# Value and key tiles of 512 tokens side by side, fewer waits in the mixer slots, a fourth down-weight buffer

## What was changed

1. Order at the start: values of 512 tokens (tiles 0 to 3) and keys of the same 512 tokens (tiles 4 to 7) run side by side, then values of the other 512 tokens (tiles 8 to 11), then their keys. The first eight weight chunks go to buffers of their own, so the ring holds more.
2. State sums of the preceding tokens are put into other slots (from slot 15 on); the column of decays that each needs is loaded tile by tile, no longer for eight tiles at once.
3. In the mixer slots of the queries, waits that others imply are dropped; the query transposes wait once, for the later of their two inputs.
4. The first two residual tiles of the output projection are loaded ahead of the attention outputs of the second half.
5. Row transposes are cut into quarters of 8 and put between the matmuls of the last four projection tiles and of the first gate and up tile.
6. A fourth buffer for down weights; the last three chunks are waited for one by one.

```diff
-GROUPS = ([("K", 0, False), ("V", 0, False), ("K", 1, False), ("V", 1, False),
+GROUPS = ([("V", 0, False), ("K", 0, False), ("K", 1, False), ("V", 1, False),
...
+TILES = ([(g, t) for t0 in (0, 4) for g in (0, 1) for t in range(t0, t0 + 4)]
+         + [(g, t) for g in range(2, len(GROUPS)) for t in range(8)])
...
-ST_SLOT = {i: i + (5 if i < 16 else 1) for i in V_LIST[:16]}
+ST_SLOT = {i: 15 + n if n < 8 else i + 1 for n, i in enumerate(V_LIST[:16])}
...
+    first_w = [sb(f"first_w{i}", [128, 4, 512], BF16, XT + 4096 * i) for i in range(8)]
...
+    wd.append(sb("wd3", [128, 4, 8, 128], BF16, WW + 6912))
...
         def q_transposes(i):
             n = QN[i]
-            t.wait_ge(dv_skT, 2 + 8 * (col(i) // 4 + 1))
-            if n:
-                t.wait_ge(ac_qT, n)
-            t.wait_ge(dv_sq, n + 1)
+            if n % 32 == 0:
+                t.wait_ge(dv_skT, 2 + 8 * (col(i) // 4 + 1))
+                if n:
+                    t.wait_ge(ac_qT, n)
+
+            t.wait_ge(dv_q, n + 1)
             for h in range(4):
                 mm = t.transpose(TBb[:, 512 + h * 128:512 + (h + 1) * 128],
                                  sqr[i % 2][:, h * 128:(h + 1) * 128], ident[:])
-            t.wait_ge(dv_q, n + 1)
...
         def scores(i):
-            t.wait_ge(dv_halo, col(i) // 4 + 1)
-            t.wait_ge(ac_G, 16 + 8 * (col(i) // 4 + 1))
-            if n:
-                t.wait_ge(dv_snm, n)
-                if n // 8 * 7 + tt - 1 > 0:
-                    t.wait_ge(dv_T, n // 8 * 7 + max(tt - 1, 0))
+            if n % 32 == 0:
+                t.wait_ge(dv_halo, col(i) // 4 + 1)
+                t.wait_ge(ac_G, 16 + 8 * (col(i) // 4 + 1))
+                if n:
+                    t.wait_ge(dv_snm, n)
+            if n and tt < 2:
+                t.wait_ge(dv_T, n // 8 * 7)
...
         for c in range(8):
-            t.wait_ge(d_ring[c], 16)
-            t.wait_ge(d_xp[c], 32)
+            t.wait_ge(d_xp[c], 16)
+            t.wait_ge(d_xm1[c], 16)
             for i in range(8):
...
+        for c in range(8):
+            if c % 2 == 0:
+                t.wait_ge(d_xq[c // 2], 16)
+            for i in range(8, 12):
+                if c == 0:
+                    t.wait_ge(dv_bank, BN[i - 8])
+                mm = dense_mm(i, c, i - 8)
+                if c == 7:
+                    mm.then_inc(pe_dense, 1)
+            if c % 2 == 1:
+                t.wait_ge(d_c, 48)
+                gsum(4 + c // 2)
...
                 for kt in range(32):
-                    if u == 0 and (mat, kt) in ((0, 24), (1, 6), (1, 18)):
-                        row_transposes(5 if mat == 0 else (6 if kt == 6 else 7))
+                    if u == 0 and kt % 4 == 2:
+                        row_quarter(16 + 8 * mat + kt // 4)
...
         for c in range(8):
-            x_chunk(c, 0)
+            g.dma_start(out=xp[0][:, 4 * c:4 * c + 4, :],
+                        in_=x_pre[0][:, 4 * c:4 * c + 4, :]).then_inc(d_xp[c], 16)
             w_chunk(c)
-            x_chunk(c, 1)
+            w_chunk(8 + c)
+        for c in range(4):
+            g.dma_start(out=xp[1][:, 8 * c:8 * c + 8, :],
+                        in_=x_pre[1][:, 8 * c:8 * c + 8, :]).then_inc(d_xq[c], 16)
...
-                if k % 8 == 7:
-                    y.wait_ge(d_elst, 16 * (n + 1))
-                    with nc.allow_non_contiguous_dma(reason="a column of decays for each head and chunk"):
-                        for h in range(4):
-                            y.dma_start(out=el[:, n // 16, n // 8 % 2, h, :],
-                                        in_=e_sp[n // 16][n // 8 % 2][:, h * 128:(h + 1) * 128]
-                                        .rearrange("t d -> d t")).then_inc(d_el[n // 8], 16)
+                y.wait_ge(d_elst, 16 * (n + 1))
+                if n % 8:
+                    y.wait_ge(d_el[n // 8], 16 * (n % 8))
+                with nc.allow_non_contiguous_dma(reason="a column of decays for each head"):
+                    y.dma_start(out=el[:, n // 16, n // 8 % 2, :, tok(k):tok(k) + 1],
+                                in_=e_sp[n // 16][n // 8 % 2][tok(k):tok(k) + 1, :]
+                                .rearrange("t (h d) -> d h t", h=4)).then_inc(d_el[n // 8], 16)
...
             if i in (124, 128):
                 half = (i - 124) // 4
+                if half:
+                    y.wait_ge(dv_sq, 64)
+                    xr_load(0)
+                    xr_load(1)
                 y.wait_ge(pe_dense, i)
...
-            if q >= 3:
-
-                p = q - 3
+            if q >= 4:
+
+                p = q - 4
```

More of the change, by code:

```diff
@@ L24 @@
 SCALE = float(1.0 / np.sqrt(np.float64(D)))
-GROUPS = ([("K", 0, False), ("V", 0, False), ("K", 1, False), ("V", 1, False),
+GROUPS = ([("V", 0, False), ("K", 0, False), ("K", 1, False), ("V", 1, False),
            ("K", 0, True), ("V", 0, True)] + [("Q", c, True) for c in range(4)]
           + [("K", 1, True), ("V", 1, True)] + [("Q", c, True) for c in range(4, 8)])
-SLAB_OF = [0, 2, 1, 3, 0, 2, 4, 5, 6, 7, 1, 3, 8, 9, 10, 11]
-NT = 8 * len(GROUPS)
+SLAB_OF = [2, 0, 1, 3, 0, 2, 4, 5, 6, 7, 1, 3, 8, 9, 10, 11]
+TILES = ([(g, t) for t0 in (0, 4) for g in (0, 1) for t in range(t0, t0 + 4)]
+         + [(g, t) for g in range(2, len(GROUPS)) for t in range(8)])
+NT = len(TILES)
 RING = 13
[L33 to L37, removed]
+TILES += [(g, t) for g in range(len(GROUPS), len(GROUPS) + 8) for t in range(8)]
+K_LIST = [i for i in range(NT) if GROUPS[TILES[i][0]][0] == "K"]
+V_LIST = [i for i in range(NT) if GROUPS[TILES[i][0]][0] == "V"]
+Q_LIST = [i for i in range(NT) if GROUPS[TILES[i][0]][0] == "Q"]
+E_LIST = [i for i in range(NT) if GROUPS[TILES[i][0]][0] != "V"]
+KT_LIST = [i for i in K_LIST if GROUPS[TILES[i][0]][2] or TILES[i][1] == 7]
 KN = {i: n for n, i in enumerate(K_LIST)}
@@ L42 @@
 KTN = {i: n for n, i in enumerate(KT_LIST)}
-BN = {i: n + 1 for n, i in enumerate([0, 1, 2, 3, 8, 4, 5, 9, 6, 7]
-                                     + [i for i in range(10, NT) if i not in QN])}
+BN = {i: n + 1 for n, i in enumerate(i for i in range(NT) if i not in QN)}
 NB = len(BN)
-G_SLOT = {0: -1, 1: 7, 2: 8, 3: 8, 4: 9, 5: 9, 6: 10, 7: 10}
-KT_SLOT = {7: 12}
-ST_SLOT = {i: i + (5 if i < 16 else 1) for i in V_LIST[:16]}
+ST_SLOT = {i: 15 + n if n < 8 else i + 1 for n, i in enumerate(V_LIST[:16])}
 NG = len(GROUPS) + 8
@@ L86, with ring_use @@
       (64, 72), (72, 80), (80, 86)]
+def ring_use(n):
+    return n // RING + (1 if n % RING >= 8 else 0)
 class Count:
@@ L154, in build_program @@
     vr = ([sb(f"vr{i}", [128, 512], BF16, P0 + 8192 + 1024 * i) for i in range(2)]
-          + [sb(f"vr{i}", [128, 512], BF16, XT + 40960 + 1024 * i) for i in range(2, 6)])
+          + [sb(f"vr{i}", [128, 512], BF16, XT + 40960 + 1024 * i) for i in range(2, 7)])
+    first_w = [sb(f"first_w{i}", [128, 4, 512], BF16, XT + 4096 * i) for i in range(8)]
     ring = [sb(f"ring{i}", [128, 4, 512], BF16, RG + 4096 * i) for i in range(RING)]
@@ L207, in build_program @@
     junk = [sb(f"junk{i}", [128, 512], BF16, WW + 11520 + 1024 * i) for i in range(4)]
+    junk2 = [sb(f"junk2{i}", [128, 512], BF16, WW + 19712 + 1024 * i) for i in range(4)]
     Y = [sb(f"Y{i}", [128, 512], F32, WW + 15616 + 2048 * i) for i in range(4)]
@@ L256, in build_program @@
     d_xp = [sem(f"d_xp{i}") for i in range(8)]
+    d_xq = [sem(f"d_xq{i}") for i in range(4)]
     d_xm1 = [sem(f"d_xm1{i}") for i in range(8)]
@@ L269, in build_program @@
     d_x1 = [sem(f"d_x1{i}") for i in range(4)]
-    d_wst, d_wd = sem("d_wst"), [sem(f"d_wd{i}") for i in range(3)]
+    d_wst, d_wd = sem("d_wst"), [sem(f"d_wd{i}") for i in range(4)]
     d_out0, d_out1 = sem("d_out0"), sem("d_out1")
@@ L277, in kind, with tok @@
     def kind(i):
-        return GROUPS[i // 8][0] if 0 <= i < NT else None
+        return GROUPS[TILES[i][0]][0] if 0 <= i < NT else None
     def main(i):
-        return GROUPS[i // 8][2]
+        return GROUPS[TILES[i][0]][2]
     def col(i):
-        return GROUPS[i // 8][1]
+        return GROUPS[TILES[i][0]][1]
+    def tok(i):
+        return TILES[i][1]
     def el_before(i):
         kv = col(i)
-        if i % 8 == 0:
+        if tok(i) == 0:
             return el[:, 0, kv // 4, kv % 4, 7:8]
-        return el[:, 1, kv // 4, kv % 4, i % 8 - 1:i % 8]
+        return el[:, 1, kv // 4, kv % 4, tok(i) - 1:tok(i)]
     def pe_program(t):
@@ L310, in dense_mm @@
                     x = (xt if main(i) else xp)[tt // 4][:, j, (tt % 4) * 128:(tt % 4 + 1) * 128]
-                mm = t.matmul(bank(bank_of(i)), x,
-                              ring[(i // 8 * 8 + c) % RING][:, j % 4, :], start=(j == 0), stop=(j == 31))
+                mm = t.matmul(bank(b), x, w_[:, j % 4, :], start=(j == 0), stop=(j == 31))
             return mm
         def dense(i):
-            if i < 10:
-                t.wait_ge(ac_G, i - 7)
+            g, tt = TILES[i]
+            if i < 14:
+                t.wait_ge(dv_bank, BN[i - 4])
```

(160 more changed lines are left out.)

119 lines of the change are left out of this document (49 added, 70 removed).

## The program it belongs to

```python
q, k, v = x @ Wq, x @ Wk, x @ Wv           # 32 query heads, 8 key/value heads of 128
g = k
o_lin = gla_scan(softmax(q), softmax(k), v, log_sigmoid(g) / 16)
y = sliding_window_attn(rope(q), rope(k), v)         # window 64
x = layernorm(x + (0.5 * y + 0.5 * o_lin) @ Wo)
h = silu(x @ dequantize(gate)) * (x @ dequantize(up))
x = layernorm(x + h @ dequantize(down))
```

## Where the time went without the edit

| what | us |
|---|---|
| median of 3 runs (5294.22 to 5318.42) | 5295.5 |
| the profiled execution | 5282.78 |
| span of its slowest core, core 5 | 5281.2 |
| span of the eight cores | 5276.2, 5243.7, 5243.2, 5273.7, 5243.1, 5281.2, 5241.0, 5268.4 |
| TensorE matmuls busy | 5125.0 (97%) |
| VectorE busy | 2855.0 (54%) |
| ScalarE busy | 883.8 (17%) |

### One profiled run, no edit

One profiled execution on the slowest core, in us unless ns is written; L12 is line 12 of the kernel. 1 busy time (PEld: TensorE's weight loads), 2 busy tenths in 40 slices (PEclk: granted clock), 3 DMA queues, 4 the chain that ended last, 5 costly groups with the idle time before them and its releaser, 6 DMA issues.

```text
span 5281.2 us, 66042 instructions; the slowest of 8 cores (5241.0 to 5281.2 us)
## 1 busy us (share of the span) xinstructions
PE 5125.0 (97%) x24768; PEld 2363.2 (45%) x24768; DVE 2855.0 (54%) x3554; ACT 883.8 (17%) x2631; POOL 244.0 (5%) x344
## 2 busy tenths in 40 slices
PE   6999999998998999999999999999999999999998
PEld 2444544553444444444444444444444444444443
DVE  1344764772203799888998899889881000000001
ACT  2322552552114000000000000000000101120111
POOL 1000000000000000000000000000000000000000
PEclk9999999999999999999999999999999999999999
DMA  9554233346656132222222222222223545684545
GB/s 166 80 89 76 55 74 67 79 107 153 153 148 177 36 121 94 94 93 88 95 93 94 88 92 94 94 93 87 94 87 120 171 158 169 206 264 156 173 167 184
DMA packets 256616, 624.37 MB, mean 118 GB/s; under 512 B 36496, under 2 KB 89360, under 8 KB 250160
## 3 DMA queue, kind: packets, MB, share of 16 engines
q1 hardware_dynamic: 211440, 469.92, 26.1%
q0 software_dynamic: 44864, 150.23, 15.0%
HBM read 591.43 MB, written 153.68 MB: 141 GB/s over the span
## 4 chain that ended last, share of the span: by engine, by line
PE 89%; DMA 5%; another core or an unknown queue 2%; issue 1%; ACT 1%; DVE 1%; SPq 0%; POOL 0%; DVEq 0%; ACTq 0%; POOLq 0%
PE ps L522 45%; PE ps L527 22%; PE ps L311 19%; DMA ring<-wqkv 2%; DMA ring<-wo_t 1%; DMA wd<-wd_sp 1%; PE ps L302 1%; PE ps L401 0%; DMA xr<-x_res 0%; DMA ly<-y_sp 0%; SPq L1317 0%; PE ps L383 0%; ACT Pm L1068 0%; PE ps L387 0%
## 5 line engine op out<-in xcount | busy, mean ns | idle before, releaser
L522 PE MATMUL ps<-x1T,ws 128*128 128x512 bf16 x11008 | 2377.0, 379 | 0.0
L522 PEld LDWEIGHTS ps<-x1T,ws 128*128 128x128 bf16 x11008 | 1077.1, 98 | 1298.2 <-issue 0.6
L527 PE MATMUL ps<-wd,hb 128*128 128x512 bf16 x5504 | 1195.8, 381 | 13.2 <-DMA wd<-wd_sp 13.2
L527 PEld LDWEIGHTS ps<-wd,hb 128*128 128x128 bf16 x5504 | 540.1, 98 | 668.8 <-issue 24.6
L851 DVE TENSOR_TENSOR ws<-ws,ss 128x2048 bf16<-128x2048 int16 x344 | 765.7, 2286 | 8.8
L311 PE MATMUL ps<-ring,xt 128*128 128x512 bf16 x3072 | 680.9, 380 | 8.2 <-DMA ring<-wqkv 8.0
L990 DVE TENSOR_TENSOR yrow<-ps,X 128x512 f32<-128x512 f32 x64 | 40.0, 684 | 1124.0 <-PE ps L527 1124.0
L1193 ACT ACTIVATE SG<-ps 128x512 f32<-128x512 f32 x172 | 102.7, 597 | 2253.8 <-PE ps L522 2170.1
L311 PE MATMUL ps<-ring,oT 128*128 128x512 bf16 x2048 | 451.2, 383 | 25.5 <-DMA ring<-wo_t 12.9
L311 PEld LDWEIGHTS ps<-ring,xt 128*128 128x128 bf16 x3072 | 298.3, 98 | 365.8 <-issue 26.4
L842 DVE TENSOR_TENSOR ws<-ws 128x4096 int16<-128x4096 int16 x172 | 386.6, 2288 | 8.8
(11 more groups left out here) (122 smaller groups left out, 2320.5 us busy)
## 6 DMA issues: line engine op xcount, KB each, us to landing
wd<-wd_sp SPq DMA_DIRECT2D x160, 1024.0 KB, 5.0
wd_sp<-wst SPq DMA_DIRECT2D x32, 2752.0 KB, 8.9
ring<-wqkv POOLq DMA_DIRECT2D x128, 512.0 KB, 16.2
pk<-pk_t SPq DMA_DIRECT2D x86, 528.0 KB, 4.0
ring<-wo_t POOLq DMA_DIRECT2D x64, 512.0 KB, 14.2
dpk<-dpk_t SPq DMA_DIRECT2D x32, 744.0 KB, 12.0
h_sp<-hst SPq DMA_DIRECT2D x172, 128.0 KB, 1.7
xr<-x_res SPq DMA_DIRECT2D x64, 256.0 KB, 4.0
```

The lines of the kernel that those rows point to most:

```text
L522: mm = t.matmul(bank(b + mat), ws[f % 4][:, mat * 33 + kt, :], x1T[half][:, kt, :], start=(kt == 0), stop=(kt == 31))
L527: return t.matmul(bank(down_bank(G, tt)), hb_at(kt, kt + 1)[:, 0, tt * 128:(tt + 1) * 128], wd[(11 * G + c) % 3][:, :, kt - CH[c][0], :], ...
```

## Forecast, written ahead of the run

TensorE, with a matmul running for 97% of the span, sets the end; transfers bound the start. Terms 14 + 6 + 9 + 12 + 5 + 11 + 7 = 64 us give 5231.5, taken as 5235 us, range 5208 to 5268.

## Measured

Faster: a run takes 1.2% less time than it did.

| | before | changed |
|---|---|---|
| median of 6 runs each, us | 5294.86 | 5232.24 |
| profiled execution, span of its slowest core, us | 5281.2 | 5224.8 |
| TensorE matmuls busy, us | 5125.0 | 5110.3 |

The ratio is 0.9879, with a 95% interval of 0.9865 to 0.9893: 1.2% faster. Runs in which the cores of one half of the chip show a lower granted clock than the others are left out of the ratios and of every comparison (one of the changed kernel's six, of 5613.98 us, is such a run), and on the chip of the experiments they were many, so that some experiments rest on one or two times, and all of them on the lengths of their stages in one profile each.

A forecast was written before the change was run, and what follows sets the result against it.

The forecast's parts named there:

- Query slots: 64 mixer slots of the queries: fewer waits halve the 15.2 us of issue time at the scores, 7 us gained.
- The start: Reordered first tiles and state sums: 14 us from covered waits, 6 us from the clock, 9 us from the decays.
- value tiles would cover them: First tiles: only four key tiles, not eight, wait for VectorE and ScalarE while value tiles run; 14 us gained.
- the clock would fall less: First tiles at the start: a granted clock that falls less, 6 us gained.
- the state sums would lose their wait for the decays: State sums of the preceding tokens: the wait of 8.9 us for the decays goes, 9 us gained.
- The residual load: Output projection: issuing the residual load earlier removes a single wait of 12.6 us, 12 us gained.
- The row transposes: Last projection tiles: quarter transposes no longer wait in a row for their evictions, 5 of 7.0 us gained.
- The fourth down buffer: Down projection: every weight chunk can be asked for one chunk earlier, 11 of 13.2 us of waits gained.
- The way to the other side: Query slots: VectorE 1.3 us late in each of 64 adds 83 us, giving 5318 us; no separate chance given.

## Afterwards

### Why the prediction was right, and where its sum was not

The total came out, 5232 us against a forecast of 5235. Which parts would gain was mostly right; that the total came within 3 us is luck, for the terms missed in both directions. A gain of 29 us at the start that hardly came was made up mostly by query slots, a residual load and down weights that gave 18 us more than forecast (20 + 15 + 13 = 48 in place of 7 + 12 + 11 = 30). The profiled stages account for 52 us (the slowest cores differ by 56.4), the medians differ by 62.6; the rest is not assigned.

**The main cause.** The kernel is 1.2% faster because TensorE, which sets the end, lost idle time in three places that do not depend on one another. About 20 us are wait instructions before the scores of the 64 query slots: with those alone taken out of the kernel before, 18 of them came. 15 us are one wait for a residual tile loaded too late: with that load alone put back, 16 came back. 13 us are waits for down weights while the hidden values are reloaded: with three buffers again, 13 came back. The reordered start gave 4 us on the profiled cores (about 10 in the profiles on the chip of the experiments), where 29 were forecast. The four stages of the slower cores went from 316.9, 851.8, 2888.3 and 1202.8 us to 312.6, 832.0, 2873.2 and 1189.9.

**Query slots: mechanism right, size too small.** The forecast took half of 15.2 us of issue time before the scores as the gain, 7 us. All of it went, and the stage became 19.8 us shorter. Dropping the waits before the scores alone, in the kernel before, took that stretch from 851.8 to 833.8 us; putting four waits that had been met at least 140 us earlier before the scores of the changed kernel took it from 832.0 back to 850.7. What counted was that there were five wait instructions and not what they waited for. They stood behind a small matmul that waits for VectorE's state; the reading that fits is that they were issued only after it, at some 0.1 us each, for the slots in which that matmul is absent or its state was long ready took 8.84 and 8.88 us with or without the extra waits. The forecast gives no reason for taking half; one wait remained in most slots, and it does not show.

**The start: the step that failed.** The forecast said that with four keys in place of eight waiting for VectorE and ScalarE, value tiles would cover them (14 us), that the clock would fall less (6 us), and that the state sums would lose their wait for the decays (9 us). The covering happened: between 60 and 120 us TensorE ran 224 matmuls in place of 177, at a clock of 0.97 in place of 0.89. What was overlooked is how the decays travel. Each key tile's row of decays is stored to memory through one row buffer and read back as a column, and the change made that reading back tile by tile, which the forecast counted only as a gain: a wait of 8.9 us that would go. Now a column load goes out between any two stores, in the same queue. Among the bulk transfers such a load took 16 to 21 us and the stores of 2 KB behind it 13 to 18 us; without a load ahead of it no store took over 6.6 us, at the same DMA share. ScalarE waited 9.0, 14.9 and 10.5 us for the buffer, and TensorE stood for 9.3 and 10.5 us, between 120 and 240 us, at a clock of 0.89 and 0.91; the wait for the state sums grew from 8.9 to 12.1 us. So the gain was given back within the next 120 us of the trace. With six row buffers instead of one, the stores being as slow as ever, both waits vanished, the own tokens began at 283.1 us, 34 us earlier than in the kernel before (29 were forecast), and the kernel took 5202.1 us on a chip on which the changed kernel would take some 5218 (an estimate by the ratio of 0.9879). So the row buffer is shown by a run to be what held TensorE; that the column loads are what makes the stores slow is read from the profiles, and no run loads the columns of eight tiles at once again. The transfers of weights and x did not take the gained time back.

The page "DMA: Bandwidth & Descriptors" of the Trainium skill says, under "Queues, rings and completion order", that each DMA engine takes turns between the queues that have work, packet by packet. That is about different queues, and the trace agrees as far as it goes: a store issued at 102.8 us, with no column load on its way ahead of it, landed within 5.5 us beside the bulk transfers of GpSimd's queue, and in a quiet moment within 1.8 us. The slow stores had a column load ahead of them in their own queue; the one issued at 110.5 us took 16 us.

**The residual load: right.** 12 us forecast, 15 measured. With only this load put back behind the attention outputs a wait of 11.8 us returned, and the stretch grew by 16 us. The clock fits the rest: around this wait it was 0.79 and then 0.87 over 40 us (0.78 and 0.88 in the kernel before), and 1.00 in the changed kernel.

**The row transposes: forecast 5 us, gain none.** TensorE's waits for evictions of transposes fell from 11.7 us (7.0 for VectorE, 4.7 for ScalarE) to 2.9, but the first gate matmul now waits 4.5 us for the last eviction, and with the residual load put back the stretch took 2889.3 us against 2888.3 before. Some waiting between the transposes was exchanged for a wait behind them.

**The fourth down buffer: right.** 11 us forecast, 13 measured. With three buffers the down projection took 1202.5 us, as before the change (1202.8), with four 1189.9. Waits of up to 8.3 us returned around the reload of hidden values, with a clock of 0.83 in the 20 us around the longest, so that a wait there costs more than its length.

**The way to the other side did not come.** The query transposes now wait for the later of their inputs; had VectorE been 1.3 us late in each slot, the time would have been 5318 us. No wait for that input shows among TensorE's waits. All edits in the slots but the fewer waits before the scores, this one among them, made 2 us less together.

### What to carry to other kernels

In this kernel a wait that another one implies was free in slots where nothing ahead of it had to wait, and cost about 0.1 us behind a wait that was only just met: count the wait instructions that stand behind such a wait, in a loop of 64 slots they were 20 us. When a transfer is cut into pieces that go earlier, look at what stands behind each piece in its queue and at who waits for that: here a store with one buffer, and more buffers brought back 24 us at the start. And a sum of terms can come out right with several of them wrong; only the lengths of the stages tell.

### What the hardware showed that was not expected

Wait instructions on values met at least 140 us before are not free: four of them lengthened a slot from 8.90 to 9.32 us, though not in the slots where nothing ahead of them had to wait (8.84 and 8.88 us). A 2 KB store took 1.2 us in quiet moments, at most 6.6 us among bulk transfers, and up to 18.3 us there when a column load of 2 KB was on its way ahead of it in the same queue. And in each profile one core of each pair is 20 to 45 us longer (5224.8 beside 5194.2 us for cores 3 and 2 of the changed kernel), with the same program. In the changed kernel the difference of the means lies in the start, the own tokens and the projection (6, 10 and 12 us); gate and up show none in any profile, the down projection none here and up to 12 us in others. Which of the two cores it is changes from run to run. Its cause was not looked for.
